# Attention layer with residual and layernorm: a loop over pairs of groups written out as 32 groups on every engine

### What does this kernel compute?

```python
def heads(t):
    return t.reshape(b, s, N_HEADS, D_HEAD).transpose(0, 2, 1, 3)
q = heads(x @ Wq + bq)
k = heads(x @ Wk + bk)
v = heads(x @ Wv + bv)
scores = jnp.einsum('bhqd,bhkd->bhqk', q, k) * scale
scores = jnp.where(mask[:, None] == 0, -jnp.inf, scores)
attn = jax.nn.softmax(scores, axis=-1)
out = jnp.einsum('bhqk,bhkd->bhqd', attn, v)
out = out.transpose(0, 2, 1, 3).reshape(b, s, D_MODEL)
return out @ Wo + bo
...
x = _layernorm(x + _L0_gnn_ref(x, adj, ...), axis=-1)
```

### What was edited?

The helper that every engine calls no longer makes a hardware loop. It calls `group` 32 times with plain integers, so that each engine's program holds all groups one after the other, there is no branch back, and every wait is for a constant. The order of the work on each engine, its operations, buffers and semaphores stay as they are.

```diff
--- before.py
+++ after.py
@@ -106,14 +106,9 @@
     def exists(g):
         return not isinstance(g, int) or g >= 0
 
-    def all_groups(eng, group):
-        group(0, 0, 0)
-        group(1, 1, 0)
-        with eng.Fori(1, NG // 2 - 1) as k:
-            group(2 * k, 0, k)
-            group(2 * k + 1, 1, k)
-        group(NG - 2, 0, NG // 2 - 1)
-        group(NG - 1, 1, NG // 2 - 1)
+    def all_groups(group):
+        for g in range(NG):
+            group(g, g % 2, g // 2)
 
     with ExitStack() as ctx:
         def sb(name, shape, dt):
...
             load_x(0, 0)
             load_x(1, 1)
-            all_groups(sp, group)
+            all_groups(group)
             turn_probs(LAST, SLOTS - 1)
             store(LAST - 1, 0)
...
-            all_groups(pool, group)
+            all_groups(group)
...
-            all_groups(act, group)
+            all_groups(group)
...
-            all_groups(dve, group)
+            all_groups(group)
...
-            all_groups(pe, group)
+            all_groups(group)
...
```

### Where does the old version spend its time?

How to read it: one execution, slowest core, us unless ns; L and a number is a source line. 1 busy time by engine, 2 the same in 40 slices (tenths; PEclk the granted TensorE clock), 3 DMA queues, 4 the chain that set the end, 5 groups by cost and what they waited for, 6 DMA issues and landing times.

```text
span 909.2 us, 34909 instructions
## 1 busy us (share of the span) xinstructions
PE 870.0 (96%) x11784; PEld 606.9 (67%) x11784; DVE 809.6 (89%) x3449; ACT 689.1 (76%) x1745; POOL 273.0 (30%) x386
## 2 busy tenths in 40 slices
PE   6989999999999999999999999999999999999954
PEld 4666667777666777666777666777766677766632
DVE  5789899989899999999999999998989999999984
ACT  5787788777787887777877778877778788777761
POOL 0122233332323333323333223333232333322222
PEclk9999999999999999999999999999999999999967
DMA  8277887876678877678877677787667887667863
GB/s 301 60 148 135 140 175 172 179 160 151 129 166 179 176 161 148 149 143 176 179 167 169 125 151 168 172 178 167 142 137 159 179 177 161 149 148 149 149 140 93
DMA packets 362287, 143.33 MB, mean 158 GB/s; under 512 B 340752, under 2 KB 344848, under 8 KB 361872
## 3 DMA queue, kind: packets, MB, share of 16 engines
q1 hardware_dynamic: 362256, 142.93, 73.3%
HBM read 42.21 MB, written 16.78 MB: 65 GB/s over the span
## 4 chain that ended last, share of the span: by engine, by line
PE 71%; DVE 21%; issue 4%; DMA 2%; DVEq 1%; ACT 0%; SPq 0%; POOL 0%; POOLq 0%; ACTq 0%
PE proj_ps L610 57%; PE score_ps L610 7%; PE av_ps L610 6%; DVE masked L497 6%; DVE p_pair L484 5%; DVE stats L526 3%; DVE y L523 3%; DVE qT_lo L477 1%; DVE v_parts L470 1%; DMA pT<-p_pair 1%; DVE minus_max L497 1%; DVE inv_sum L506 1%; DMA w_land<-weights 1%; DVE attn L511 0%; DMA aT<-a_pair 0%
## 5 line engine op out<-in xcount | busy, mean ns | idle before, releaser
L412 ACT ACTIVATE probs<-masked,minus_max 128x128 f32<-128x128 f32 x1024 | 326.9, 391 | 170.3 <-DVE minus_max L497 165.9
L497 DVE CUSTOM_DVE_ANT_0 masked<-score_ps,mask 128x128 f32<-128x128 f32 x1024 | 236.9, 287 | 48.2 <-PE score_ps L610 29.8
L484 DVE SCALAR_TENSOR_TENSOR p_pair<-probs,p_pair 128x512 f16<-128x512 f32 x256 | 196.6, 768 | 1.3 <-ACT p_pair L422 1.1
L422 ACT ACTIVATE p_pair<-probs 128x512 f16<-128x512 f32 x256 | 161.3, 630 | 13.3
L610 PE MATMUL proj_ps<-wo_hi,aT 128*128 128x512 f16 x512 | 166.4, 387 | 2.4 <-DMA aT<-a_pair 1.5
L230 POOL TENSOR_TENSOR xT_lo<-xT_raw,xT_hi 128x512 f16<-128x512 f32 x60 | 70.0, 1166 | 309.3 <-ACT xT_hi L375 309.3
L610 PE MATMUL proj_ps<-xT_hi,wq_hi 128*128 128x256 f16 x512 | 141.3, 276 | 11.3 <-DVE wq_lo L578 7.9
L610 PE MATMUL proj_ps<-xT_hi,wk_hi 128*128 128x256 f16 x512 | 140.3, 274 | 2.6 <-DVE qT_lo L477 2.4
L610 PE MATMUL proj_ps<-xT_lo,wq_hi 128*128 128x256 f16 x512 | 140.7, 275 | 0.0
L610 PE MATMUL proj_ps<-xT_hi,wq_lo 128*128 128x256 f16 x512 | 140.7, 275 | 0.0
L610 PE MATMUL proj_ps<-xT_hi,wk_lo 128*128 128x256 f16 x512 | 139.7, 273 | 0.0
(11 more groups left out here) (58 smaller groups left out, 1523.0 us busy)
## 6 DMA issues: line engine op xcount, KB each, us to landing
xT_raw<-x_cols SPq DMA_DIRECT2D x32, 512.0 KB, 4.3
x_in<-x_rows SPq DMA_DIRECT2D x32, 512.0 KB, 5.0
out<-y SPq DMA_DIRECT2D x64, 256.0 KB, 2.6
adj_in<-adj SPq DMA_DIRECT2D x32, 128.0 KB, 2.4
pT<-p_pair SPq DMA_TRANSPOSE x256, 3.1
w_land<-weights SPq DMA_DIRECT2D x2, 1024.0 KB, 7.7
w_land<-weights SPq DMA_DIRECT2D x4, 256.0 KB, 5.5
x_res<-weights SPq DMA_DIRECT2D x1, 1024.0 KB, 9.6
```

Source lines behind the costliest of these rows:

```text
L412: ins = act.activation(probs[s % 2][:, j * S:(j + 1) * S], masked[s % 2][:, j], ACT.Exp, bias=minus_max[s % 2][:, j:j + 1], scale=-1.0)
L422: act.activation(p_pair[s % NT][:, 0:HW], probs[s % 2][:], ACT.Copy, scale=P_UP).then_inc(p_hi_done, 1)
L484: dve.scalar_tensor_tensor(out=p_pair[s % NT][:, HW:2 * HW], in0=probs[s % 2][:], scalar=P_UP, in1=p_pair[s % NT][:, 0:HW], op0=ALU.mult, ...
L497: ins = dve.tensor_tensor_reduce(masked[s % 2][:, j], score_ps[j][:, s % HC], mask[par][:, s // KC], -EXP_SCALE, 3.0e38, ALU.add, ALU.min, ...
```

### What were the times without the change?

| | |
|---|---|
| median of 3 runs | 911.61 us (910.68 to 912.45) |
| profiled execution: time, span | 910.95 us, 909.2 us |
| granted TensorE clock, mean of the span | 0.986 |
| TensorE matmul busy | 870.0 us (96%) |
| VectorE busy | 809.6 us (89%) |
| ScalarE busy | 689.1 us (76%) |
| GpSimd busy | 273.0 us (30%) |
| DMA queue 1 (all data) | 73.3% of the 16 engines |
| chain that ended last | PE 71%, DVE 21%, issue 4%, DMA 2% |

### Faster or slower?

Faster: a run takes 0.71% less time than it did.

| | before | after |
|---|---|---|
| median, 8 runs each | 911.05 us (910.0 to 912.45) | 905.91 us (901.94 to 907.45) |
| ratio, 95% interval | | 0.9929 [0.9914, 0.9944] |
| profiled execution: time, span | 910.95 us, 909.2 us | 906.47 us, 904.7 us |
| TensorE matmul busy | 870.0 us | 870.5 us |
| data queue, share of 16 engines | 73.3% | 81.6% |

The kernel is 0.7% faster, clear of the interval. TensorE has the same work as before, so what went is time in which it stood. The chain shows where: it now runs through TensorE nearly all the way, where 21% of it was VectorE's.

The account below looks back on a forecast made before the run. The prediction took TensorE to bound the loop, so only its idle time could be won: 2.6 + 2.4 = 5.0 us, less perhaps half a microsecond, so 911.6 - 4.6 = 907.0 us, between 904.5 and 911.5.

Parts of the forecast that it names:

- What bounds the kernel: Inside the loop: TensorE, busy 55.62 of 56 us at granted clock 1.00, so only its idle time can be won.
- Which waits go: At each branch back: TensorE's 0.19 us for issue and 0.19 us for the low part of q, 13 times each.
- The sum: Over the loop's branches: 2.6 + 2.4 = 5.0 us won, less perhaps half a microsecond, giving 907.0 us.
- The 0.5 us set aside for waits that come back: Elsewhere in the kernel: perhaps half a microsecond of the 5.0 us gain lost to waits that reappear.
- That the two waits add up: At the branch back: TensorE's issue wait, 2.6 us, and its low-q wait, 2.4 us, summed to 5.0 us.
- Other engines and the waits' arithmetic: In the loop: other engines' branches and the arithmetic for waits lie under TensorE's work and bring nothing.
- The code: On the instruction queues: 0.40 MB grows roughly five times to some 2 MB; neither bandwidth nor transposes should feel it.
- The way to a slower kernel: In 28 groups: late instruction fetches stop TensorE or VectorE some 0.5 us each, 14 us, about 921 us; slower: chance 0.11.

### Why was the prediction right, and where its sum was wrong?

**The main cause.** The branch back to the start of the loop, at the end of each turn of two groups, held VectorE back by 0.57 us, and through it TensorE; once that is gone, TensorE's own branch is what is left, some half of the cost. With VectorE's program alone written out, two groups took 53.66 us in place of 53.97 us; with TensorE's alone 54.05 us; with both 53.40 us, the same as with all five engines written out. Over 29 groups, counted from the same matmul near the start of the loop to that near its end, the trace lost 7.22 us (782.42 to 775.20 us), and the kernel went from 911.05 to 905.91 us, ratio 0.9929 [0.9914, 0.9944].

**What bounds the kernel.** The prediction said TensorE, busy 55.62 of 56 us at a granted clock of 1.00, so that only its idle time can be won. That holds: after the change it is busy for 56.00 of 56 us, and its matmuls took 870.5 us against 870.0 us.

**Which waits go.** The prediction named two, TensorE's 0.19 us at its branch and its 0.19 us for the low part of q (the second of the two float16 parts of that projection), which VectorE delivers late because of its own branch. Both are gone. VectorE's gap fell from 0.57 to 0.07 us, and the low part of q is ready 0.42 us before TensorE comes for it.

**The sum: this step failed in its size.** It was 2.6 + 2.4 = 5.0 us, by the column of waits, less 0.5 us. Two groups took 0.57 us less, where the column had 0.38: by the starts of the slots the two stops cost 0.26 and 0.25 us, and the rest lies in differences of a few hundredths. The idle time is counted from the modelled end of the last matmul, and matmuls overlap (these take 0.27 us and start 0.11 us apart), so that some 0.07 us of each stop is hidden under the one before; starts subtracted from starts hide nothing. Over 13 branches back 0.57 us makes about 7.4 us where the prediction had 5.0. The 0.5 us set aside for waits that come back was about right: in the 29 groups of the profile after, five small delays cost 0.81 us in all. The median fell by 5.1 us and by the ratio by 6.5 us, against a forecast of 4.6 us; the error was small beside the range.

**That the two waits add up: wrong as told.** The prediction added the two waits as if each were a cost of its own. Had it been so, TensorE written out alone would have won half. It won nothing: 912.07 us, ratio 0.9997 [0.9981, 1.0013]. TensorE's own stop lay beside VectorE's delay: without it TensorE waited for VectorE one slot earlier, for about as long. It counts only once VectorE's gap is gone: with VectorE's program alone written out the kernel took 907.04 us, and TensorE stood for issue 13 times, 2.7 us in all. The sum came near all the same, because the change takes away both branches at once. The chain of waits before showed that the path ran through VectorE: DVE is 21% of it, in stretches of some 13.5 us once a turn, from the scores before the branch to the low part of q (start us, length us, work; some of its lines):

```profile
398.43 0.29 DVE masked L497
...
405.67 0.29 DVE masked L497
...
411.16 0.80 DVE qT_lo L477 x2
412.00 2.79 PE proj_ps L610 x24
```

The two stops together, 0.26 + 0.25 us, are nearly the 0.57 us of VectorE's gap.

**Other engines and the waits' arithmetic.** The prediction said that the branches of the other engines, and the register arithmetic for the values that waits compare with, bring nothing. With TensorE and VectorE alone written out the kernel took 905.12 us and the 29 groups 775.12 us, so the other three engines' branches are worth nothing here. With 14 groups a turn, where the waits are still on register values, 11 of the 28 groups in the loop kept the pace of constants; the others were slower by small waits whose cause stays open.

**The code.** Five times 0.40 MB was forecast and 2.05 MB came. No instruction came late on the path: TensorE has no wait for issue in its matmuls after the change. The prediction said that neither bandwidth nor the transposes would feel it. The data queue did, with a share of 81.6% in place of 73.3% for the same bytes, but it cost nothing that counts: the transposes of the probabilities landed after 3.4 in place of 3.1 us (median), and TensorE's matmuls waited 3.8 us for them in all, against 4.1 us before. The way to a slower kernel, late fetches at some 0.5 us a group, did not happen for straight code. It exists, though, for branches: with four groups a turn each of the six branches stopped TensorE for 3.51 to 4.04 us, VectorE for up to 6.1 us, and the kernel took 945.39 us, ratio 1.0359 [1.0332, 1.0387]. With 14 groups a turn the single branch cost 6.6 us and the kernel took 916.88 us. Of these 6.6 us 1.66 us are the clock's: after the stop TensorE's granted clock was 0.50 for some 3 us, and so it was after each stop with four groups a turn. With two groups a turn the 14 turns moved 0.40 MB in all, about what six groups of straight code need, so that body stayed on the chip and its branch was cheap. By what the queues moved, one group of TensorE's program is (1.52 - 0.29) / 26 = 0.047 MB: a body of 0.095 MB was kept, one of 0.19 MB was not. By the same working VectorE's is (0.31 - 0.11) / 26 = 0.008 MB a group: by its stops at the branch, 0.015 MB was kept and 0.031 MB was not. The Trainium skill, "Runtime: NRT & Kernel Launch", section "Instruction fetch mechanics", states that TensorE holds 128 KiB of instructions, that the next page of code is fetched while the current one runs, and that a taken branch whose target lies outside the current window of two pages, of 16 KiB each, waits for a fetch. The traces agree with the first two, with the numbers just given. With the third they agree for the long bodies, at a stop of 3.5 to 5 us on TensorE; but the kept body of 0.095 MB is itself longer than two such pages, and its 13 branches brought nothing in again and cost TensorE 0.26 us each. Here the measurement decides.

**What stays open.** Of VectorE's 0.57 us at a cheap branch, how much is the branch itself and how much the few register instructions at the head of the loop was not tried. Why TensorE's clock fell once near 50 us in the profile after, and what makes the small waits with 14 groups a turn, is open too.

### What carries over to other kernels?

Where one engine is full and the loop's branch shows as a short wait for issue, look in the chain for the engine that is really late, and take away its branch first; writing out the full engine alone won nothing here. Size such a gain from the starts of the same matmul in two turns, not from the idle column. Between a short loop whose code is kept and a program written out in full, neither body tried here was safe: with 4 and with 14 groups a turn a branch that had cost 0.57 us cost some 6 us, so read the bytes of the instruction queues, which say whether the body is brought in again.

### What did the runs show of the hardware that was not expected?

- The instruction queues are split: with TensorE's program alone written out q8 moved 1.52 MB and q14 0.11 MB; with VectorE's alone q8 moved 0.28 MB and q14 0.31 MB. q8 carries TensorE's instructions and q14 those of VectorE and, as it moved 0.53 MB with everything written out, of the others.
- While TensorE's code streams in, the data queue looks busier for the same 142.93 MB: 73.3% before and 74.0% with VectorE written out, but 80.2% with TensorE written out and 81.6% with everything. Stores took 4.6 us to land (median) in place of 2.6 us. TensorE didn't feel it here: its matmuls waited 3.8 us in all for the transposed probabilities, against 4.1 us before.
- After each of the seven stops of 3.5 to 4.9 us at a branch of a long body TensorE's granted clock fell to 0.50, the lower of its two levels (1.2 of 2.4 GHz), and its q matmuls started 0.21 us apart in place of 0.11 us. The 0.19 us stops of the kernel before left it at 1.00.
- In the profiled execution after, TensorE's granted clock fell to a mean of 0.62 between 48 and 52 us and was back at 1.00 from 54 us. TensorE had been busy for 2.37 of the 4 us up to 50 us; in the profile before it was busy for 2.37 of the same 4 us too, and its clock stayed at 1.00. Its v matmuls started some 0.43 us apart in place of some 0.22 us, which cost 1.57 us. The profile with four groups a turn shows such a fall too, to 0.50 between 56 and 58 us.
